# Cross-attention on eight cores: GpSimd and VectorE exchange the low parts of the probabilities and the running sums

## What was changed

GpSimd computes the low parts (L) where it computed the running sums (G), and VectorE the running sums where it computed the low parts. Each keeps the place that the event has in SCHEDULE. The running sum of a block lies in a bank of its own in PSUM; only the block's last addition writes to SBUF, to a buffer that is now single. The bank it takes was that of the turned maxima, turned sums and spread scales, which now share the bank of the turned keys; each waits for whoever used the bank before it in the list.

```diff
--- before.py
+++ after.py
@@ -142,7 +142,7 @@
 
 SCHEDULE = plan()
 
-SPARE = [e for e in SCHEDULE if e[0] in ("M", "D", "R")]
+SPARE = [e for e in SCHEDULE if e[0] in ("K", "M", "D", "R")]
 
 
 def upto(eng, sem, count):
@@ -460,7 +460,7 @@
     keyT, val, qkT, o_all, sc = W["keyT"], W["val"], W["qkT"], W["o_all"], W["sc"]
     phi, plo, maskb, ident = W["phi"], W["plo"], W["maskb"], W["ident"]
     top = sb("top_scores", [P, 2, QB], F32)
-    acc = sb("prob_sums", [P, 2, QB], F32)
+    acc = sb("prob_sums", [P, QB], F32)
     turned = sb("turned_max", [P, 4, P], F32R)
     scaled = sb("turned_scale", [P, 4, P], F32)
     scale = sb("scale", [P, QB], F32)
@@ -468,7 +468,7 @@
     sums, rsum = sb("sums", [P, 4], F32), sb("rsum", [P, 4], F32)
     x0T = sb("x0T", [P, B, KD], F32)
 
-    s_bank, k_bank, spare, shift_bank, o_bank = W["bank"][0:3], W["bank"][3], W["bank"][4], W["bank"][5], W["bank"][6:8]
+    s_bank, spare, sum_bank, shift_bank, o_bank = W["bank"][0:3], W["bank"][3], W["bank"][4], W["bank"][5], W["bank"][6:8]
     q_bank = (W["bank"][3], W["bank"][5])
     u_bank = (W["bank"][6:8], W["bank"][1:3], W["bank"][6:8], W["bank"][4:6])
 
@@ -515,19 +515,28 @@
 
     def keys_from(j):
 
-        both = k_bank[:, :].rearrange("p (k n) -> p k n", k=KD)
+        both = spare[:, :].rearrange("p (k n) -> p k n", k=KD)
         return both if j < UNITS - 1 else both[:, :, 0:P]
 
-    def spare_free(pe, n):
-
-        if n > 0:
-            kind, block = SPARE[n - 1]
-            if kind == "M":
-                pe.wait_ge(negmax_done, block + 1)
-            elif kind == "D":
-                pe.wait_ge(sums_done, 2 * block + 1)
-            else:
-                pe.wait_ge(scale_done, block + 1)
+    def spare_free(pe, event):
+
+        n = SPARE.index(event)
+        if n == 0:
+
+            pe.wait_ge(q_done, 1)
+            return
+        kind, *at = SPARE[n - 1]
+        if kind == "K":
+            b, j = at
+            pe.wait_ge(k_done, keys_upto(b, j))
+            if j == UNITS - 1:
+                pe.wait_ge(x0_done, b + 1)
+        if kind == "M":
+            pe.wait_ge(negmax_done, at[0] + 1)
+        if kind == "D":
+            pe.wait_ge(sums_done, 2 * at[0] + 1)
+        if kind == "R":
+            pe.wait_ge(scale_done, at[0] + 1)
 
     block = W["block"]
 
@@ -600,18 +609,10 @@
                 pool.wait_ge(val_high, len(GROUPS) * b + g + 1)
                 pool.tensor_tensor(val[:, a:z, 1, :], raw[:, a:z, :], val[:, a:z, 0, :].bitcast(F32), ALU.subtract
                                    ).then_inc(val_done, 1)
-            if kind == "G":
+            if kind == "L":
                 v, = at
-                n, c = divmod(v, CH)
-                if c == 0:
-                    continue
-
-                if c == 1:
-                    upto(pool, acc_turned, n - 1)
-                else:
-                    pool.wait_ge(sum_done, sums_upto(v - 1))
-                pool.wait_ge(exp_done, v + 1)
-                pool.tensor_tensor(acc[:, n % 2, :], slot(v - 1) if c == 1 else acc[:, n % 2, :], slot(v), ALU.add).then_inc(sum_done, 1)
+                pool.wait_ge(high_done, v + 1)
+                pool.tensor_tensor(plo[:, v % PR, :], slot(v), phi[:, v % PR, :].bitcast(F32), ALU.subtract).then_inc(low_done, 1)
 
     @block.scalar
     def _(act):
@@ -711,7 +712,7 @@
                         dve.scalar_tensor_tensor(out=keys_at(1, j)[:, k, :], in0=keys_from(j)[:, k, :], scalar=W["g1col"][:, k:k + 1],
                                                  in1=keys_at(0, j)[:, k, :].bitcast(F32), op0=ALU.mult, op1=ALU.subtract).then_inc(k_done, 1)
                 if j == UNITS - 1:
-                    dve.tensor_copy(x0T[:, b, :], k_bank[:, :].rearrange("p (k n) -> p k n", k=KD)[:, :, P]).then_inc(x0_done, 1)
+                    dve.tensor_copy(x0T[:, b, :], spare[:, :].rearrange("p (k n) -> p k n", k=KD)[:, :, P]).then_inc(x0_done, 1)
             if kind == "A":
                 s, = at
                 n, c = divmod(s, CH)
@@ -747,10 +748,20 @@
                 dve.wait_ge(score_out, v + 1)
                 dve.scalar_tensor_tensor(out=slot(v), in0=slot(v), scalar=maskb[:, n // 2, c:c + 1], in1=shift_bank[:, :],
                                          op0=ALU.add, op1=ALU.add).then_inc(sub_done, 1)
-            if kind == "L":
+            if kind == "G":
                 v, = at
-                dve.wait_ge(high_done, v + 1)
-                dve.tensor_tensor(plo[:, v % PR, :], slot(v), phi[:, v % PR, :].bitcast(F32), ALU.subtract).then_inc(low_done, 1)
+                n, c = divmod(v, CH)
+                if c == 0:
+                    continue
+                dve.wait_ge(exp_done, v + 1)
+
+                upto(dve, sum_done, sums_upto(v - 1) if c > 1 else (CH - 1) * n)
+                if c == CH - 1:
+                    upto(dve, acc_turned, n)
+                if v == 1:
+                    dve.wait_ge(u_low, 4 * KD)
+                dve.tensor_tensor(acc[:, :] if c == CH - 1 else sum_bank[:, :], slot(v - 1) if c == 1 else sum_bank[:, :], slot(v), ALU.add
+                                  ).then_inc(sum_done, 1)
             if kind == "D":
                 n, = at
                 dve.wait_ge(acc_turned, n + 1)
@@ -774,7 +785,6 @@
 
     @block.tensor
     def _(pe):
-        uses = 0
         for kind, *at in SCHEDULE:
             if kind == "Q":
                 n, = at
@@ -805,17 +815,11 @@
                 pe.wait_ge(F.keys_done[g], b + 1)
                 if GAINED[b][g] and g < len(GROUPS) - 1:
                     pe.wait_ge(F.gain_done[g], b + 1)
-                if (b, j) == (0, 0):
-
-                    pe.wait_ge(q_done, 1)
-                else:
-
-                    pe.wait_ge(k_done, keys_upto(*divmod(UNITS * b + j - 1, UNITS)))
-                    upto(pe, x0_done, b)
+                spare_free(pe, ("K", b, j))
                 for k in range(KD):
                     for i in range(2):
                         source = F.xn0[:, :] if 2 * j + i == CH else raw[:, 2 * j + i, :]
-                        mm = pe.transpose(k_bank[:, (2 * k + i) * P:(2 * k + i + 1) * P], source[:, k * P:(k + 1) * P], ident[:, :])
+                        mm = pe.transpose(spare[:, (2 * k + i) * P:(2 * k + i + 1) * P], source[:, k * P:(k + 1) * P], ident[:, :])
                 mm.then_inc(k_full, 1)
             if kind == "S":
                 s, = at
@@ -835,11 +839,7 @@
             if kind == "M":
                 n, = at
                 pe.wait_ge(top_done, CH * (n + 1))
-                if n == 0:
-
-                    pe.wait_ge(u_low, 2 * PAIRS // 2)
-                spare_free(pe, uses)
-                uses += 1
+                spare_free(pe, ("M", n))
                 for a in range(4):
                     mm = pe.transpose(spare[:, a * P:(a + 1) * P], top[:, n % 2, a * P:(a + 1) * P], ident[:, :])
                 mm.then_inc(top_turned, 1)
@@ -868,16 +868,14 @@
             if kind == "D":
                 n, = at
                 pe.wait_ge(sum_done, (CH - 1) * (n + 1))
-                spare_free(pe, uses)
-                uses += 1
+                spare_free(pe, ("D", n))
                 for a in range(4):
-                    mm = pe.transpose(spare[:, a * P:(a + 1) * P], acc[:, n % 2, a * P:(a + 1) * P], ident[:, :])
+                    mm = pe.transpose(spare[:, a * P:(a + 1) * P], acc[:, a * P:(a + 1) * P], ident[:, :])
                 mm.then_inc(acc_turned, 1)
             if kind == "R":
                 n, = at
                 pe.wait_ge(scaled_done, n + 1)
-                spare_free(pe, uses)
-                uses += 1
+                spare_free(pe, ("R", n))
                 pe.matmul(spare[:, :], W["ones"][:, :], scaled[:, :, :].rearrange("p a n -> p (a n)"), start=True, stop=True
                           ).then_inc(scale_full, 1)
```

## The program it belongs to

```python
# cross-attention: 64 latents attend to 1601 context rows and to themselves, 16 heads of 64
xn, ln_lat = layer_norm(ctx, g1, b1), layer_norm(layernorm(x), g2, b2)
q = ln_lat @ Wq
k, v = split(concat([xn, ln_lat], axis=1) @ Wkv)
weight = einsum('bhld,bhnd->bhln', q * scale, k * scale)      # masked rows of the context: -max
weight = softmax(weight, axis=-1)
x = x + einsum('bhln,bhnd->bhld', weight, v) @ Wout
# then causal self-attention (16 heads of 16) and a mixture of 4 experts, each added to x
```

## The kernel as it stood

| | us |
|---|---|
| time before, median of 3 runs (range) | 336.79 (335.25 to 355.19) |
| the profiled execution, its own time | 338.21 |
| its span, slowest core (cores: 328.8 to 336.3) | 336.3 |
| TensorE matmul (PE) busy | 266.8 (79%) |
| VectorE (DVE) busy | 204.1 (61%) |
| ScalarE (ACT) busy | 148.4 (44%) |
| GpSimd (POOL) busy | 116.7 (35%) |

### Its profile

How to read it: one execution, slowest core, us unless ns; L and a number is a source line. 1 busy time by engine, 2 the same in 40 slices (tenths; PEclk the granted TensorE clock), 3 DMA queues, 4 the chain that set the end, 5 groups by cost and what they waited for, 6 DMA issues and landing times.

```text
span 336.3 us, 3930 instructions; the slowest of 8 cores (328.8 to 336.3 us)
## 1 busy us (share of the span) xinstructions
PE 266.8 (79%) x1340; PEld 203.0 (60%) x1340; DVE 204.1 (61%) x377; ACT 148.4 (44%) x283; POOL 116.7 (35%) x106
## 2 busy tenths in 40 slices
PE   8376274867297776989997978997799799989996
PEld 7255153645176554657885657885466466658995
DVE  3545345336688998567888658776499721655223
ACT  3345143244556653436765275663187320115340
POOL 1205403133697773113756146442158400100000
PEclk9779678599697999599998997997779989999999
DMA  6900000013140000000006005008907000000000
GB/s 171 368 5 1 0 0 1 18 31 94 27 158 12 3 0 0 0 0 2 1 0 251 1 0 187 2 0 329 277 14 241 1 0 2 0 2 2 0 2 16
DMA packets 5233, 18.65 MB, mean 55 GB/s; under 512 B 855, under 2 KB 1884, under 8 KB 3934
## 3 DMA queue, kind: packets, MB, share of 16 engines
q1 hardware_dynamic: 5214, 18.40, 16.5%
HBM read 18.27 MB, written 0.13 MB: 55 GB/s over the span
## 4 chain that ended last, share of the span: by engine, by line
PE 41%; issue 9%; DVE 8%; ACT 2%; POOL 0%; POOLq 0%; DVEq 0%; ACTq 0%
PE bank L157 24%; PE late_bank L1220 3%; PE late_bank L1238 2%; PE sbank L1238 2%; DVE scores L748 2%; PE bank L881 2%; DVE prob_low L753 1%; PE sbank L1220 1%; PE late_bank L1131 1%; DVE turned_scale L766 1%; DVE sums L757 1%; DVE o_all L773 1%; DVE top_scores L729 1%; PE bank L852 1%; DVE negmax L736 1%
## 5 line engine op out<-in xcount | busy, mean ns | idle before, releaser
L157 PE MATMUL bank<-prob_high,val 128*128 128x512 f32 x208 | 84.4, 451 | 19.5 <-DVE prob_low L753 16.4
L157 PE MATMUL bank<-qkT,keyT 128*128 128x512 f32 x312 | 90.5, 433 | 10.0 <-DVE keyT L709 7.9
L157 PEld LDWEIGHTS bank<-qkT,keyT 128*128 128x128 f32 x312 | 63.5, 209 | 26.2 <-DVE keyT L709 9.5
L614 POOL TENSOR_TENSOR prob_sums<-prob_sums,scores 128x512 f32<-128x512 f32 x44 | 60.2, 1367 | 47.0 <-ACT scores L666 46.8
L157 PEld LDWEIGHTS bank<-prob_high,val 128*128 128x128 f32 x208 | 43.6, 209 | 39.4 <-issue 15.7
L729 DVE SCALAR_TENSOR_TENSOR top_scores<-bank,maskb,top_scores 128x512 f32<-128x512 f32 x48 | 36.0, 749 | 40.5 <-issue 27.1
L753 DVE TENSOR_TENSOR prob_low<-scores,prob_high 128x512 fp32r<-128x512 f32 x52 | 51.5, 991 | 11.3 <-ACT prob_high L672 11.3
L666 ACT ACTIVATE scores<-scores 128x512 f32<-128x512 f32 x52 | 32.8, 632 | 46.5 <-DVE scores L748 46.4
L157 PE MATMUL bank<-prob_low,val 128*128 128x512 f32 x104 | 44.9, 432 | 0.0
L656 ACT ACTIVATE scores<-bank 128x512 f32<-128x512 f32 x52 | 30.6, 589 | 23.7 <-PE bank L157 23.2
L748 DVE SCALAR_TENSOR_TENSOR scores<-scores,maskb,bank 128x512 f32<-128x512 f32 x52 | 38.4, 738 | 0.4 <-PE bank L852 0.4
(11 more groups left out here) (172 smaller groups left out, 302.4 us busy)
## 6 DMA issues: line engine op xcount, KB each, us to landing
w<-in_w SPq DMA_DIRECT2D x8, 1024.0 KB, 7.0
stage<-in_ctx SPq DMA_DIRECT2D x4, 512.0 KB, 5.8
wq<-in_wq SPq DMA_DIRECT2D x2, 512.0 KB, 6.9
stage<-in_ctx SPq DMA_DIRECT2D x4, 256.0 KB, 4.4
wk<-in_wk SPq DMA_DIRECT2D x2, 512.0 KB, 8.6
wv<-in_wv SPq DMA_DIRECT2D x1, 1024.0 KB, 5.0
wout<-in_wout SPq DMA_DIRECT2D x1, 1024.0 KB, 7.3
brow<-in_brow SPq DMA_DIRECT2D x1, 512.0 KB, 8.3
```

The source lines that it names most:

```text
L157: mm = pe.matmul(out, weights(a), moving(b), start=first and n == 0, stop=last and n == 2)
L614: pool.tensor_tensor(acc[:, n % 2, :], slot(v - 1) if c == 1 else acc[:, n % 2, :], slot(v), ALU.add).then_inc(sum_done, 1)
```

## Forecast, written ahead of the run

The prediction took the VectorE-ScalarE ring, lengthened by the sum to 3.3 us, above TensorE's 3.0 us a step, as the bound. Its terms were 336.8 + 9 + 2 + 2 + 1 less about 4: 347 us, range 339 to 354.

## Measured

The kernel now needs 6.2% more time.

The changed kernel takes 356.71 us (median of 4 runs, 355.9 to 358.1); the kernel before took 338.98 us beside it. The ratio is 1.062, with a 95% interval of 1.055 to 1.069: slower by some 20 us. The ratio compares fast executions alone, in the kernel before those of 335.25 and 336.79 us, since in some executions of any of these kernels the cores of one die show a lower granted clock and the time is some per cent longer (355.19 and 341.16 us here, which are in the median of 338.98). The forecast of slower held, but its time, 347 us, and its range, 339 to 354, were too low.

A forecast was written before the change was run, and what follows sets the result against it.

The forecast's parts named there:

- The ring: Where scores and values are both multiplied: VectorE-ScalarE turn goes from 2.65 to 3.3 us, above TensorE's 3.0 us a step.
- less work for VectorE is worth nothing where it waits: VectorE's busy time falls about 20 us, but the low parts ran while it waited for ScalarE anyway.
- the two blocks with scores and values: Second and third blocks: about 26 steps lose 0.3 to 0.6 us each, 8 to 10 us less slack.
- the stretch in which batch two is prepared: About 11 steps there lose some 2 us; VectorE, 35.02 us busy of 40, gets shorter work but idles in the gap.
- the way to 331 us: Rival: VectorE held up 100 to 140 us, relief there gives 5 us, TensorE's slow clock hides the ring; no chance given.
- the last block: Last block, without scores: stays at TensorE's pace, with no loss added.
- a credit of 4 us: Taken off the sum, about 4 us, for stretches where TensorE was late for other reasons.
- the shared bank: Block 1's turned maxima and block 0's sums wait for the key unit, near 1 us each, 2 us in all.
- low parts on GpSimd: On GpSimd they take 0.4 us longer and queue behind its preparation of keys and values: 1 us.

## Looking back

### Why the prediction was right in its direction and too small in its size

**The main cause.** VectorE and ScalarE form a ring: shift on VectorE, exponential and copy of the next scores on ScalarE, running maximum on VectorE, next shift. The change put a sum of 0.6 us behind the maximum, inside that ring, and took away a low part that had stood in the 1.2 us in which VectorE waits for ScalarE. The ring went from 2.65 to 3.24 us a chunk. With nothing but the sums moved into that waiting time, one chunk older, the kernel took 336.03 us instead of 356.71, ratio 1.000 (0.997 to 1.003) to the kernel before. Timed between landmarks of the trace (the matmuls that spread each block's maxima, and the last that spreads a scale), the four stretches in which probabilities are made had lost 20.2 us, and that one move took 20.7 out of them; what else the exchange did came to about nothing in sum.

**Right: less work for VectorE is worth nothing where it waits.** VectorE's busy time fell by 16.6 us (20 forecast; a sum was taken at 640 ns, a mean over two shapes of another subtraction, and took 691) and its idle time ahead of the maximum rose from 40.5 to 71.7 us. The ring was forecast at 3.3 us and measured at 3.24 to 3.25.

**About right, a little low: the two blocks with scores and values.** I put 8 to 10 us on them. By the stretches between landmarks they lost 6.2 and 4.4 us against the kernel before, 10.6 in all. Thirteen turns of 0.6 us each would be 7.8 in either block, so not all of the longer turns reached the time, as forecast. Of the 10.6, 5.7 and 2.9 us, 8.6 in all, went when the sums were moved into the gap.

**Wrong in size: the stretch in which batch two is prepared** (from the first maxima to the second). I gave it 2 us, because VectorE was 35.02 us busy out of 40 there and I took it for bound by its own work, so that shorter work would pay for most of the longer ring. It lost 5.0 us (56.3 to 61.3). Its rows already had the same ring in them: of its 12 maxima from 88 to 138 us, 8 stand behind 0.64 us of idle time. The kernel before, in that stretch:

```profile
103.53 0.75 DVE L729 SCALAR_TENSOR_TENSOR top_scores<-bank,maskb,top_scores 128x512 f32<-128x512 f32 x1 [0.64 <-issue]
```

and the changed one:

```profile
106.28 0.75 DVE L730 SCALAR_TENSOR_TENSOR top_scores<-bank,maskb,top_scores 128x512 f32<-128x512 f32 x1 [1.24 <-issue]
```

In the changed kernel every maximum between 95 and 139 us has the 1.24 us ahead of it: the low part's 0.6 us turned into waiting, and each sum came on top. Only three low parts of 2.4 us, 1.2 longer than the gap, had been in the way before. A busy share of 88% had hidden a ring. For the same reason the way to 331 us, in which shorter work for VectorE gave 5 us here, was wrong: the stretch lost 5.0.

**Wrong: the last block.** I said that it would stay at TensorE's pace, which gave it nothing. It was not at TensorE's pace before: VectorE needed 1.70 us a chunk for a shift of 0.73 us and a low part stretched to 1.12 beside GpSimd's sum, with no idle time between them, and TensorE's six matmuls take 1.40 where nothing holds them. The chain of the profile had named TensorE there, as the wait lies inside a matmul's record. In the changed kernel it closes a ring of its own, in which the sum waits for the exponential of the same chunk, at 2.04 us. The stretch went from 34.5 to 39.1 us. With the sums in the gap for this block alone it took 32.2 us, and the whole kernel 349.92 us, 6.8 less than the changed one.

**Wrong: a credit of 4 us** for stretches in which TensorE was late for other reasons. Nothing of the kind shows: the stretches that lost add up to 20.2 us, the start and the end agree within 0.1 us by the medians of the cores. The credit rested on no row.

**About right: the shared bank, 2 us.** The kernel before with the bank shared alone took 340.73 us, ratio 1.006 (1.000 to 1.011), and 2.6 us more by its stretches between landmarks; the two waits for a key unit were 2.6 and 1.5 us.

**Not shown as a cost: low parts on GpSimd, 1 us.** TensorE's waits that name them sum to 24.8 us on the slowest core's page, where the waits for VectorE's low parts had been 16.4. But putting the low parts back on VectorE, with the sums left behind the maximum, gave 359.71 us, not less. TensorE's waits for the low parts, then VectorE's, summed to 27.6 us there. So those waits were the ring's, seen at its last member. Whether 1 us of GpSimd's own is among them stays open.

The sum again: 2 instead of 5.0, 0 instead of 4.6, 9 instead of 10.6 and a credit of 4 that did not come make 13.2 us too little. Against it, the 3 us that I put on the shared bank and on GpSimd's low parts lie inside the measured stretches and must not be added to them. That leaves 10.2 us, and 346.8 and 10.2 make 357.0, where 356.71 was measured.

### What to carry to other kernels

Before work is moved between engines, look at where it stands in the order of its new engine: work in the gap of a ring of two engines is free up to the gap's length (here 1.24 us, 0.64 of it left beside a low part); the same work outside the gap lengthens each turn by its step (0.6 us here), and the time by that less the slack of the others. Idle time that recurs with the same length ahead of the same instruction is the sign of such a ring, also in a stretch where the engine is 88% busy. Where an instruction must wait for a result of this turn, take the one of the turn before, as the sum of the chunk one older did.

### What the runs showed of the hardware

VectorE's low part, with both operands in SBUF, took 0.68 us with GpSimd idle and 1.12 us beside GpSimd's sums, as the low part at 252.55 us of the kernel before beside this sum:

```profile
251.74 1.38 POOL L614 TENSOR_TENSOR prob_sums<-prob_sums,scores 128x512 f32<-128x512 f32 x1 [0.32 <-ACT scores L666]
```

It took 2.41 us beside GpSimd's operations over 1024 columns. One of these in the kernel with the low parts back on VectorE, VectorE first, then GpSimd (two answers):

```profile
133.37 2.41 DVE L750 TENSOR_TENSOR prob_low<-scores,prob_high 128x512 fp32r<-128x512 f32 x1
```

```profile
132.87 2.35 POOL L351 TENSOR_TENSOR stage<-stage,brow 128x1024 f32<-128x1024 f32 x1 [4.15 <-DVE stage L328]
```

VectorE's sum, with one operand in a bank, did not stretch: 0.70 us each in the last block of the kernel with the sums in the gap, while GpSimd made seven low parts without a pause, at 1.38 us each:

```profile
251.41 9.69 POOL L613 TENSOR_TENSOR prob_low<-scores,prob_high 128x512 fp32r<-128x512 f32 x7
```

The Trainium skill, "GPSIMD Engine Reference", section 1 (Specifications), says that GpSimd's SBUF interfaces are shared with VectorE, with contention for VectorE instructions with two SBUF inputs. These rows agree: 0.68 us against 1.12 and 2.41 with two such inputs, and 0.70 with one. So the exchange did give something, the last block at 1.40 us a chunk instead of 1.70 and its stretch at 32.0 us instead of 34.5, which the sum's place had hidden.
